# Causal attention: the mask of the score blocks moved from TensorE to a predicated copy on VectorE

## The edit

The score blocks of diagonal units are no longer masked. When a diagonal unit's four exponentials are made, VectorE writes zeros over those of later keys, for all four heads in one predicated copy of 128x512, and TensorE's weighing of that unit waits for it. The copy stands in VectorE's order behind the reductions of the step in which the unit's scores are made, and ahead of that step's jobs. The raw scores are masked as before.

```diff
--- before.py
+++ after.py
@@ -812,6 +812,10 @@
     return sum(CT * (qb + 1) for _, qb in BLOCKS[:n])
 
 
+def diagonals_before(n):
+    return CT * n
+
+
 def chunk_order(b, c):
 
     return b * CHUNKS + c
@@ -922,6 +926,7 @@
         ypair = m.sb("ypair", [P, CT, 2 * C])
         yT = m.sb("yT", [P, CH], F32R)
         squares = m.sb("squares", [P, 2, CT, C])
+        zeros = m.sb("zeros", [P, P])
         pS = m.ps("pS", [P, 2, 512])
         pM = m.ps("pM", [P, 4, 512])
         pO = m.ps("pO", [P, 512])
@@ -950,6 +955,7 @@
         shift_made = m.sem("shift_made")
         scores_ready = m.sem("scores_ready")
         probs_made = m.sem("probs_made")
+        cleared = m.sem("cleared")
         weighed = m.sem("weighed")
         o_copied = m.sem("o_copied")
         inv_made = m.sem("inv_made")
@@ -1071,9 +1077,7 @@
                 if 4 * e + hh >= 2:
                     pe.wait_ge(probs_made, 4 * e + hh - 1)
                 last = pe.matmul(pS[:, hh % 2, q0:CH], KT[:, b, (c * CT + t) * P:(c * CT + t + 1) * P],
-                                 QT[:, n % 3, hh, q0:CH], start=True, stop=c != qb)
-                if c == qb:
-                    last = pe.matmul(pS[:, hh % 2, q0:q0 + P], identb[:], masks[:, 0, :], start=False, stop=True)
+                                 QT[:, n % 3, hh, q0:CH], start=True, stop=True)
                 last.then_inc(scores_ready, 1)
 
             def weigh(e):
@@ -1084,6 +1088,8 @@
                 c, t = units_of(n)[u]
                 q0 = t * P if c == qb else 0
                 pe.wait_ge(probs_made, 4 * e + 4)
+                if c == qb:
+                    pe.wait_ge(cleared, diagonals_before(n) + t + 1)
                 if u == 0 and n:
                     pe.wait_ge(o_copied, n)
                 for hh in range(NH):
@@ -1275,6 +1281,7 @@
             dve.memset(warm[:, 0:1], 0.0).then_inc(warm_made, 1)
             chain.then(dve.memset(KS[:], 0.0))
             chain.then(dve.memset(QS[:], 0.0))
+            chain.then(dve.memset(zeros[:], 0.0))
             chain.then(dve.memset(QT[:].bitcast(F32), 0.0))
             chain.then(dve.memset(VA[:], 0.0))
             chain.ready()
@@ -1302,6 +1309,14 @@
                     dve.wait_ge(raw_ready, 2 * r + k + 1)
                     dve.tensor_reduce(peaks[:, t, 2 * k:2 * k + 2, c:c + 1].rearrange("p h c -> p (h c)"),
                                       pM[:, 2 * k:2 * k + 2, 0:keys], AX.X, ALU.max).then_inc(raw_free, 1)
+
+            def clear_later_keys(n, u):
+                c, t = units_of(n)[u]
+                if c == BLOCKS[n][1]:
+                    e = before_block(n) + u
+                    dve.wait_ge(probs_made, 4 * e + 4)
+                    dve.copy_predicated(probs[:, e % 2, :, t * P:(t + 1) * P], bcast(masks[:, 0, :].bitcast(mybir.dt.uint16), 1, NH),
+                                        bcast(zeros[:], 1, NH)).then_inc(cleared, 1)
 
             def make_shift(n):
                 at = QS[:, n % 3, :, :, :, ROWS:ROWS + SHIFTS]
@@ -1346,6 +1361,8 @@
                     maxima(n, u)
                     if u == len(units_of(n)) - 1:
                         make_shift(n)
+                if now is not None:
+                    clear_later_keys(*now)
                 for kind, *args in jobs:
                     if kind == "rows":
                         take_rows(*args)
```

## The program it belongs to

```python
scores = jnp.einsum('bhtd,bhsd->bhts', q, k) / jnp.sqrt(jnp.float32(HD))
causal = jnp.tril(jnp.ones((Tx, Tx), dtype=bool))
scores = jnp.where(causal[None, None], scores, jnp.float32(-1e+30))
att = jax.nn.softmax(scores, axis=-1)
y = jnp.einsum('bhts,bhsd->bhtd', att, v).transpose(0, 2, 1, 3).reshape(Bx, Tx, Cx)
x = x + y @ wo.T
```

## The kernel as it stood

| | before |
|---|---|
| time, median of 3 runs | 2479.02 us (2475.98 to 2482.42) |
| profiled execution: time, span | 2475.42 us, 2473.6 us |
| TensorE busy | 2181.2 us (88%) |
| VectorE busy | 1572.4 us (64%) |
| ScalarE busy | 1470.7 us (59%) |
| reductions to maxima on VectorE (L1303), 576 | 643.7 us |
| exponentials on ScalarE (L1168), 1152 | 627.6 us |
| scores on TensorE (L1073), 1152 | 499.5 us |
| weighing on TensorE (L1092), 2304 records | 289.5 us |

### Its profile

How to read it: one execution, slowest core, us unless ns; L and a number is a source line. 1 busy time by engine, 2 the same in 40 slices (tenths; PEclk the granted TensorE clock), 3 DMA queues, 4 the chain that set the end, 5 groups by cost and what they waited for, 6 DMA issues and landing times. The chain is left out here.

```text
span 2473.6 us, 34983 instructions
## 1 busy us (share of the span) xinstructions
PE 2181.2 (88%) x10820; PEld 1415.9 (57%) x10820; DVE 1572.4 (64%) x1902; ACT 1470.7 (59%) x2195; POOL 629.2 (25%) x804
## 2 busy tenths in 40 slices
PE   5489999969999983799999999999999997559998
PEld 2368888857888862455555544444444444535555
DVE  4667777766777764567776767666555543836555
ACT  4367777747777761456666667677777764124333
POOL 3213324251324232222212200000000000236666
PEclk9589999969999995899999999999999997579999
DMA  3000000000000000000000000000000001078976
GB/s 79 0 1 0 0 0 0 0 0 0 0 0 0 0 0 10 1 1 1 1 1 1 1 1 1 1 1 1 1 1 1 1 1 33 0 151 162 172 166 113
DMA packets 41704, 55.85 MB, mean 23 GB/s; under 512 B 16768, under 2 KB 18176, under 8 KB 41600
## 3 DMA queue, kind: packets, MB, share of 16 engines
q1 hardware_dynamic: 40880, 54.35, 10.8%
q10 hardware_dynamic: 720, 0.13, 0.0%
HBM read 52.10 MB, written 2.36 MB: 22 GB/s over the span
## 5 line engine op out<-in xcount | busy, mean ns | idle before, releaser
L1303 DVE TENSOR_REDUCE ca.peaks<-ca.pM 128x2 f32<-128x1024 f32 (+3 forms) x576 | 643.7, 1135 | 389.7 <-PE ca.pM L1056 234.3
L1168 ACT ACTIVATE ca.probs<-ca.pS 128x512 f32<-128x512 f32 (+3 forms) x1152 | 627.6, 563 | 321.1 <-PE ca.pS L1073 212.1
L1073 PE MATMUL ca.pS<-ca.QT,ca.KT 128*128 128x512 f32 (+3 forms) x1152 | 499.5, 442 | 36.3 <-ACT ca.QT L1159 19.3
L1073 PEld LDWEIGHTS ca.pS<-ca.QT,ca.KT 128*128 128x128 f32 x1152 | 218.1, 191 | 355.4 <-ACT ca.probs L1168 313.8
L1056 PE MATMUL ca.pM<-ca.KT,ca.QT 128*128 128x512 f32 (+3 forms) x1152 | 379.1, 407 | 19.5 <-DVE ca.peaks L1303 17.1
L573 ACT ACTIVATE ga.attn<-ga.pS 128x1024 f32<-128x1024 f32 x256 | 263.6, 1030 | 156.1 <-PE ga.pS L498 139.2
L722 DVE TENSOR_TENSOR ga.attn_lo<-ga.attn,ga.attn_hi 128x1024 fp32r<-128x1024 f32 x256 | 313.9, 1226 | 35.5
L1092 PE MATMUL ca.pO<-ca.probs,ca.VA 128*32 128x512 f32 (+3 forms) x2304 | 289.5, 575 | 0.1
L575 ACT ACTIVATE ga.attn<-ga.attn 128x1024 f32<-128x1024 f32 x256 | 271.6, 1061 | 30.1
L718 DVE CAST ga.attn_hi<-ga.attn 128x1024 fp32r<-128x1024 f32 x256 | 179.9, 703 | 164.8 <-ACT ga.attn L575 164.7
L1056 PEld LDWEIGHTS ca.pM<-ca.KT,ca.QT 128*128 128x128 f32 x1152 | 217.9, 197 | 51.5 <-DVE ca.peaks L1303 25.4
(11 more groups left out here) (228 smaller groups left out, 2983.9 us busy)
## 6 DMA issues: line engine op xcount, KB each, us to landing
ex.wb<-wd SPq DMA_DIRECT2D x96, 160.0 KB
ex.wb<-wd SPq DMA_DIRECT2D x48, 256.0 KB
ex.wb<-wd SPq DMA_DIRECT2D x32, 224.0 KB
ex.wb<-wd SPq DMA_DIRECT2D x80, 64.0 KB
tok.x<-x SPq DMA_DIRECT2D x16, 256.0 KB, 8.5
out<-all.H SPq DMA_DIRECT2D x16, 128.0 KB, 5.5
ro.raw<-w SPq DMA_DIRECT2D x4, 340.0 KB, 5.4
ex.wb<-wd SPq DMA_DIRECT2D x32, 28.0 KB
```

Of the source, the lines that this page charges most:

```text
L1073: last = pe.matmul(pS[:, hh % 2, q0:CH], KT[:, b, (c * CT + t) * P:(c * CT + t + 1) * P], QT[:, n % 3, hh, q0:CH], start=True, stop=c != qb)
L1168: act.activation(probs[:, e % 2, hh, q0:CH], pS[:, hh % 2, q0:CH], ACT.Exp, scale=float(HD) ** -0.5).then_inc(probs_made, 1)
L1303: dve.tensor_reduce(peaks[:, t, 2 * k:2 * k + 2, c:c + 1].rearrange("p h c -> p (h c)"), pM[:, 2 * k:2 * k + 2, 0:keys], AX.X, ALU.max).th ...
```

## Forecast, written ahead of the run

The prediction took TensorE's queue to set the causal stage's pace, with each diagonal weighing waiting for reduction and copy. A net loss of 0.55 us on average over 64 units, about 35 us, gave 2513 us, between 2488 and 2536.

## Timing with the edit

New time over old: 1.0103, so slower.

| | before | after |
|---|---|---|
| time, median | 2480.72 us (4 runs, one more than in the table before) | 2506.36 us (2500.46 to 2510.44, 4 runs) |
| ratio, 95% interval | | 1.0103 [1.0076, 1.013] |
| profiled execution: span | 2473.6 us | 2503.9 us |
| first to last weighing | 1009.58 to 2078.69 us | 1007.95 to 2109.22 us |

The kernel is 25.6 us slower. From the first weighing to the last it took 1069.1 us before and takes 1101.3 us now, so the stage's 32.2 us account for the whole difference of 30.3 us between the two profiled executions.

What follows compares the result with a forecast made beforehand.

Steps and rivals of the forecast that it cites:

- the step that named it: Diagonal steps: the copy stands behind the step's last reduction and the next weighing waits for it; order matters, not VectorE's load.
- The price of the late weighing: Diagonal steps: weighing 0.7 us late, about 1 us where a shift is made, about 0.3 us without reductions.
- the prediction's terms, 2.07 less 0.04, 1.18 and 0.70: Diagonal step: weighing to last reduction, less the mask's 0.04 us; that reduction's first part; copy 0.6 us plus 0.1 signalling.
- the estimate of 0.6: VectorE: each 128x512 predicated copy takes 0.6 us, half of a 1226 ns two-operand 128x1024 operation; 39 us for 64.
- The average: Diagonal units: 0.55 us of net loss on average over 64 units, about 35 us or 1.4%.
- TensorE's queue: Causal stage: TensorE sets the pace with hardly a gap, so whatever delays the weighing delays all that follows.
- 26 us in all: TensorE: removing 256 mask matmuls, 0.16 us ahead of a weighing, 0.04 ahead of raw scores, 0.1 on average, frees about 26 us.
- The net forecast: Whole kernel: loses about 35 us, 1.4%, to 2513 us; chance of slower by over 0.3% 0.86.
- the claim that all the freed time but 0.04 us a step is lost: Diagonal steps: only the mask ahead of raw scores shortens the loop, by 0.04 us; other freed TensorE time falls into the wait.
- that loop: Diagonal step: weighing, raw scores, their reductions, copy, next weighing in series; the weighing starts 0.7 us late.
- The way to the other side: Reductions mostly finish early, the copy hides under TensorE's next two scores: 26 us gained, about 2453 us; faster by over 0.3%: 0.07.
- the sum: Whole kernel: 0.55 us of net loss on average over 64 diagonal units, about 35 us, giving 2513 us.

## Looking back

### Why the prediction was right

It said 2513 us, slower by 1.4%; 2506.36 us were measured, slower by 1.03%, inside the range of 2488 to 2536.

**The main cause is the weighing's wait for the copy, and the step that named it held.** The prediction said that the copy's place counts, not its load: it stands behind the step's last reduction, and the next weighing, in TensorE's fixed order, waits for reduction and copy in series. TensorE's idle time ahead of the weighing that the copy ended is 36.1 us after the change. With the same copies written where nobody reads them, and the weighing not waiting (so that later keys stay in it), the kernel took 2472.75 us, 31.5 us less than the changed one by the ratios (0.9976 and 1.0103 of before). With a second copy ahead of the first it took 2535.93 us, 33.0 us more than the changed one, of 39 us that 64 copies take at 0.61 us from the start of each to the start of what follows: most of a copy's length goes into the time.

**The price of the late weighing was right, in part because its errors cancel.** The prediction had 0.7 us in a common diagonal step, about 1 us where a shift is made, about 0.3 us in steps without reductions, and 0.6 us for the copy. In the second batch's block of queries 3072 to 3583 the time from one weighing to the next grew by 0.70 and 0.59 us in the common steps, and by 1.15 us in the step with the shift (1.35 to 1.41 us in five of the first batch's blocks). In the last unit of all, which has no reductions, it grew by 0.34 us. The step that grew by 0.70 us went from weighing to reduction in 1.94 us, from there to the copy in 1.14 and from there to the next weighing in 0.86, 3.94 us in all; the prediction's terms, 2.07 less 0.04, 1.18 and 0.70, make 3.91. Copy and signalling took 0.16 us more than it had for them, and the way to the copy 0.13 us less. What follows a copy on VectorE starts 0.61 us behind it, although the record is 0.72 us long: the estimate of 0.6 met the first.

**The average was too high: 0.55 us of net loss in each of 64 units, where 0.40 was measured (25.6 / 64).** The prediction doesn't say how it came to 0.55. In the trace 13 of the 64 copies stand behind a shift and 9 in steps without reductions; at its own prices of 1, 0.3 and, for the other 42, 0.7 us the average would be 0.70, or 45 us, so that the total came as near as it did is partly luck. The term that was too high is the block's last diagonal unit, which the prediction didn't set apart from the others. In the trace after the change the weighing waits for the copy in none of these units but that of the kernel's last block, and the 16 of them are 0.12 us shorter on average. Timeline before, in the same block, from its predecessor's weighing to its own:

```profile
1786.20 0.64 PE L1092 MATMUL ca.pO<-ca.probs,ca.VA 128*32 128x256 f32 x8
...
1789.21 0.59 ACT L1159 ACTIVATE ca.QT<-ca.pX 64x512 fp32r<-64x512 f32 x1
1789.86 0.73 PE L1073 MATMUL ca.pS<-ca.QT,ca.KT 128*128 128x512 f32 x2 [1.28 <-ACT ca.QT L1159]
...
1790.52 0.42 PE L1092 MATMUL ca.pO<-ca.probs,ca.VA 128*32 128x128 f32 x8
```

and the same stretch after:

```profile
1805.83 0.64 PE L1098 MATMUL ca.pO<-ca.probs,ca.VA 128*32 128x256 f32 x8 [0.86 <-DVE ca.probs L1318]
...
1808.38 0.59 ACT L1165 ACTIVATE ca.QT<-ca.pX 64x512 fp32r<-64x512 f32 x1
1808.42 0.72 DVE L1318 COPY_PREDICATED ca.probs<-all.masks,ca.zeros 128x512 f32<-128x512 uint16 x1
1809.03 0.73 PE L1079 MATMUL ca.pS<-ca.QT,ca.KT 128*128 128x512 f32 x2 [1.29 <-ACT ca.QT L1165]
1809.69 0.42 PE L1098 MATMUL ca.pO<-ca.probs,ca.VA 128*32 128x128 f32 x8
```

In that unit TensorE waits for ScalarE, which turns the next block's queries, 1.28 us before and 1.29 us after. The copy, at 1808.42, runs while TensorE waits anyway, and the period is 0.46 us shorter (4.32 to 3.86), so part of the lateness is given back. There the bound is not TensorE's queue, which the prediction took it to be throughout.

**The mask matmuls were priced too high: 26 us in all, by starts of neighbouring matmuls, 0.1 us each.** The starts were read rightly: in the trace before, the distances from the 256 masks to the next matmul sum to 24.6 us. But that is not what a mask is worth. Taken off alone, with no copy in their place, the masks gave 10.7 us (2466.8 us beside 2477.27). In a trace of that kernel, and of the same block, they are worth 0.26 to 0.35 us per unit of four in the first three diagonal units, 0.07 to 0.09 us each, and nothing in the last one, which ScalarE paces. The clock takes back a part: where one of the two traces has the lower clock, the kernel with the masks off is 8.1 us slower. Ahead of a weighing a mask is worth 0.07 us and not the 0.16 to the next start, for without it the weighing starts 0.27 us behind the score, and with it 0.34. Before:

```profile
1782.76 0.33 PE L1073 MATMUL ca.pS<-ca.QT,ca.KT 128*128 128x256 f32 x1
...
1782.94 0.23 PE L1076 MATMUL ca.pS<-all.masks,all.identb 128*128 128x128 bf16 x1
...
1783.10 0.85 PE L1092 MATMUL ca.pO<-ca.probs,ca.VA 128*32 128x384 f32 x8
```

and with the masks off and no copy:

```profile
1783.96 0.33 PE L1079 MATMUL ca.pS<-ca.QT,ca.KT 128*128 128x256 f32 x1
...
1784.23 0.85 PE L1096 MATMUL ca.pO<-ca.probs,ca.VA 128*32 128x384 f32 x8
```

Ahead of raw scores it is the other way round: from a weighing to the reduction of the step's last raw scores it took 2.06 us before, as the rows below show, and 1.94 after the change (1798.20 to 1800.14), so a mask there is worth 0.12 us and not 0.04:

```profile
1779.86 1.07 PE L1092 MATMUL ca.pO<-ca.probs,ca.VA 128*32 128x512 f32 x8
...
1781.92 2.36 DVE L1303 TENSOR_REDUCE ca.peaks<-ca.pM 128x2 f32<-128x1024 f32 x2 [0.43 <-PE ca.pM L1056]
```

The net forecast suffered little, since it had put most of these 26 us into the wait: the copy alone, with the masks left on (2515.46 us), cost 36.2 us, which is 0.57 us in each of 64 units and near the 0.55 that was forecast for both together. But the claim that all the freed time but 0.04 us a step is lost was too strong. With the masks left on beside the copy, that block's four diagonal units were 0.11 to 0.16 us longer than after the change, 0.53 us together, and the same masks cost 0.89 us without a copy: some 40% is lost. What a middle unit keeps, 0.11 to 0.13 us, is the 0.12 us by which the way to the reduction gets shorter. The reasoning on that loop held, and its 0.04 us was too small.

**The way to the other side did not come about.** It needed reductions that are done early enough for the copy to hide under the next two scores. Even with the copy free, that is with the masks off and no copy at all, the kernel took 2466.8 us and not 2453.

**The clock was not in the sum.** TensorE's granted clock over the stage, from the first weighing to the last (the stretch, its length, busy us and count of matmuls, weight loads, VectorE, ScalarE and GpSimd, then the granted clock, the share of the DMA engines and GB/s), before:

```profile
1009.60:2079.30 1069.70, 1007.77 (x5729) 526.05 (x5728) 677.90 (x721) 708.04 (x1316) 107.10 (x233) 0.99 0.00 1
```

and after:

```profile
1008.00:2109.80 1101.80, 1004.91 (x5479) 518.08 (x5478) 718.05 (x785) 710.12 (x1316) 108.14 (x233) 0.97 0.00 1
```

By the clock's records it was at 1.2 GHz for 23.9 us of the stage before and for 61.4 us after. Of the 32.2 us between the two traces' stages 18.4 us lie in the 254 periods between weighings in which neither trace has the lower clock, and 13.8 us in the other 33. The latter also hold waits, so what the clock alone cost isn't told apart there. It can't stand in for the wait: the kernel with the copies set aside and no wait has 47.8 us at 1.2 GHz in its stage, 13.6 us less than after the change. At half the clock that much can have cost 6.8 us at most (an estimate from two traces), of the 31.5 us between the two kernels. The kernel with the masks off and no copy has 54.6 us at 1.2 GHz, nearly as much as after the change, and is faster than before.

### What to carry to other kernels

Moving work from a busy engine to one with idle time is priced by the place in the receiver's order, not by its idle share: VectorE was 64% busy, and 0.6 us copies still cost TensorE most of their length (36.2 us for 64 of them, with the masks left on), because they stood behind a reduction and ahead of a fixed-order consumer. Before such a move, take from the timeline when the receiver is free at that point and when the consumer needs the result; then look unit by unit for places where the consumer waits for a third engine, since there a delay costs nothing and a gain brings nothing. What a small matmul is worth is read from a trace without it: the distance to the next start gave 0.16 and 0.04 us here where 0.07 and 0.12 were right. If the consumer could take the result a unit later, with another buffer, the wait would have room to hide; that was not tried here.

### What the runs showed of the hardware

With matmuls removed, TensorE's clock was lower. In the traces, with only the masks taken off, the stage's time at 1.2 GHz rose from 23.9 to 54.6 us, though the stage was 6.0 us shorter (1063.1 us to 1069.1); in the runs the mean clock was 0.923 to 0.927 in eight of nine, and 0.928 to 0.932 in the twelve of the kernel before beside them. Most of the low stretches lie in or just behind the diagonal units, where TensorE's matmuls get narrow and it waits for ScalarE, 1.28 us at a time. One such stretch shows here after the change (the stretch, its length, busy us and count of matmuls, weight loads, VectorE, ScalarE and GpSimd, then the granted clock, the share of the DMA engines and GB/s):

```profile
1808.00:1816.00 8.00, 6.66 (x29) 3.02 (x30) 2.42 (x4) 5.31 (x10) 0.00 (x0) 0.79 0.00 0
```

The first unit of the next block, which starts in it, took 3.77 us in place of 2.89. The time at the lower clock goes with the time of whole runs: of the runs with the masks off, the one with a mean clock of 0.932 took 2455.46 us, and one with 0.923 took 2473.32. The Trainium skill (TensorE: Matmul & The Clock Gate, Part 1: The HAM clock gate) says that a block in the hardware gates TensorE's clock by how busy it has been of late; the traces agree in so far as the clock fell where TensorE had been waiting and had little to do, and was low for longer with less work there.

The predicated copy of 128x512 f32 with a uint16 predicate took 0.72 us, longer than half of a 128x1024 operation with two operands, 1226 ns in the trace of before. The Trainium skill (VectorE: DVE Perf Modes, The TRN2 errata) gives an fp32 tensor_tensor of 512 elements as 691 ns, with a fixed cost in each instruction; for the copy that is close to the 723 ns of the trace. Halving the 1226 ns was the wrong way to the record's length. What counted on VectorE was the 0.61 us from a copy's start to that of the next instruction, and for TensorE the 0.86 us to the start of the weighing.
